# A cast moved from VectorE to ScalarE, and fewer DMA semaphores, in a linear-attention and mixture-of-experts layer

## The diff under test

The cast of the normalised chunk from X to Y1B, ahead of the expert phase, goes from VectorE to ScalarE. The GpSimd queue takes turns among six DMA semaphores instead of eight, and the SyncE queue among three instead of four.

```diff
         self.dmalanes = {"gpsimd": ["dGP0", "dGP1", "dGP2", "dGP3",
-                                    "dGP4", "dGP5", "dGP6", "dGP7"],
-                         "sync": ["dSP0", "dSP1", "dSP2", "dSP3"],
+                                    "dGP4", "dGP5"],
+                         "sync": ["dSP0", "dSP1", "dSP2"],
                          "scalar": ["dACT0"]}
...
-                P.op("vector", [bY1c[mc]], [bXc[mc]],
-                     lambda m=mc: V.tensor_copy(Y1v[:, m, :],
-                                                Xv[:, m, 0:HALF]))
+                P.op("scalar", [bY1c[mc]], [bXc[mc]],
+                     lambda m=mc: S.activation(Y1v[:, m, :], Xv[:, m, 0:HALF],
+                                               AF.Copy))
```

More of the change, by code:

```diff
@@ L211, in build_nc @@
                   "dGP0", "dGP1", "dGP2", "dGP3", "dGP4", "dGP5",
-                  "dGP6", "dGP7", "dSP0", "dSP1", "dSP2", "dSP3", "dACT0"):
+                  "dSP0", "dSP1", "dSP2", "dACT0"):
             sems[s] = st.enter_context(nc.semaphore(s))
@@ L670, in build_nc @@
         P.barrier_wait("sync", [(s, P.count[s])
-                                for s in ("dSP0", "dSP1", "dSP2", "dSP3")])
+                                for s in ("dSP0", "dSP1", "dSP2")])
         P.barrier_wait("gpsimd", [(s, P.count[s])
-                                  for s in ("dGP0", "dGP1", "dGP2", "dGP3",
-                                            "dGP4", "dGP5", "dGP6", "dGP7")])
+                                  for s in ("dGP0", "dGP1", "dGP2",
+                                            "dGP3", "dGP4", "dGP5")])
         P.barrier_wait("scalar", [("dACT0", P.count["dACT0"])])
```

## The program it belongs to

```python
xx = jnp.pad(x, ((0, 0), (1, 0), (0, 0)))[:, :-1]          # previous token
xk = x * time_mix_k + xx * (1 - time_mix_k)                # xv, xr alike
k, v, r = proj(xk, Wk), proj(xv, Wv), proj(xr, Wr)         # 1024 x 1024
state = kv_t + decay * state                               # scan over tokens
o = r_t * (time_first * kv_t + state)
x = layernorm(x + layernorm(out) @ Wo.T)

scores = sigmoid(x @ gate_w.T)                             # 8 experts, best 2
for e in range(8):
    h = square(relu((x * w_t[:, None]) @ wu[e].T))         # 1024 -> 2048
    acc = acc + h @ wd[e].T                                # 2048 -> 1024
x = layernorm(x + acc)
```

## Baseline

| | |
|---|---|
| time, median of 2 (range) | 2610.01 us (2608.21 to 2611.82) |
| time of the profiled execution | 2611.16 us |
| its span, slowest core (of 2603.1 to 2609.6) | 2609.6 us |
| mean granted TensorE clock, each core | 0.919 to 0.921 |
| TensorE matmuls, busy | 2212.6 us, 85% |
| VectorE / ScalarE / GpSimd, busy | 974.6 / 383.6 / 360.1 us |
| share of the chain of waits: TensorE / VectorE / DMA | 78% / 11% / 5% |
| ScalarE, 128x1024 to bf16 (line 594), mean | 1023 ns |

### Profiler output for the unedited kernel

One profiled execution on the slowest core, in us unless ns is written; L12 is line 12 of the kernel. 1 busy time (PEld: TensorE's weight loads), 2 busy tenths in 40 slices (PEclk: granted clock), 3 DMA queues, 4 the chain that ended last, 5 costly groups with the idle time before them and its releaser, 6 DMA issues.

```text
span 2609.6 us, 25200 instructions; the slowest of 8 cores (2603.1 to 2609.6 us)
## 1 busy us (share of the span) xinstructions
PE 2212.6 (85%) x9712; PEld 954.0 (37%) x9712; DVE 974.6 (37%) x1086; ACT 383.6 (15%) x380; POOL 360.1 (14%) x245
## 2 busy tenths in 40 slices
PE   0468749999999999999925865899999999999993
PEld 0123203444444444444302321344444444444440
DVE  1367553222322222332374955322223322223224
ACT  0111101111111111111301110111111111111121
POOL 0121000202112020220011100020202202021200
PEclk9779759999999999999957976899999999999995
DMA  7316102464463654536049512236545364644601
GB/s 149 48 20 96 19 15 33 68 94 65 65 97 44 97 78 73 77 53 105 5 57 214 79 25 33 33 44 98 78 71 78 52 97 66 96 65 65 97 1 64
DMA packets 84116, 177.21 MB, mean 68 GB/s; under 512 B 1824, under 2 KB 2976, under 8 KB 84000
## 3 DMA queue, kind: packets, MB, share of 16 engines
q0 software_dynamic: 79632, 158.61, 40.7%
q1 hardware_dynamic: 4368, 16.99, 2.1%
HBM read 325.81 MB, written 8.39 MB: 128 GB/s over the span
## 4 chain that ended last, share of the span: by engine, by line
PE 78%; DVE 11%; DMA 5%; issue 3%; ACT 2%; DVEq 0%; POOL 0%; ACTq 0%; POOLq 0%; SPq 0%
PE U L289 77%; DMA KV<-xT 4%; DMA out<-A 1%; DVE A L417 1%; DVE B L374 1%; DVE X L482 1%; DVE A L642 1%; PE U L500 1%; ACT TR L594 1%; DVE X L478 1%; DVE A L638 1%; DVE D L369 1%; DVE BR L374 0%; DVE B L598 0%; DVE B L456 0%
## 5 line engine op out<-in xcount | busy, mean ns | idle before, releaser
L289 PE MATMUL U<-B,W 128*128 128x512 bf16 x7040 | 1553.5, 382 | 213.7 <-DVE B L374 120.6
L289 PEld LDWEIGHTS U<-B,W 128*128 128x128 bf16 x7040 | 690.5, 98 | 1078.1 <-issue 264.9
L612 DVE TENSOR_TENSOR X<-U,X 128x1024 f32<-128x1024 f32 x256 | 313.5, 1225 | 559.1 <-PE U L289 559.1
L289 PE MATMUL U<-BR,W 128*128 128x512 bf16 x2304 | 505.4, 381 | 10.8 <-DVE B L437 9.7
L594 ACT ACTIVATE TR<-U 128x1024 bf16<-128x1024 f32 x256 | 262.0, 1023 | 1527.6 <-PE U L289 1527.6
L289 PEld LDWEIGHTS U<-BR,W 128*128 128x128 bf16 x2304 | 223.9, 98 | 290.7 <-issue 28.5
L564 POOL TENSOR_TENSOR B<-Y1B,WBt 128x1024 bf16<-128x1024 bf16 x112 | 233.7, 2116 | 413.3 <-PE U L289 413.3
L598 DVE TENSOR_TENSOR B<-TR 128x1024 bf16<-128x1024 bf16 x128 | 88.7, 693 | 364.6 <-ACT TR L594 364.6
L598 DVE TENSOR_TENSOR BR<-TR 128x1024 bf16<-128x1024 bf16 x128 | 88.6, 692 | 362.7 <-ACT TR L594 362.7
L281 POOL DMA_DIRECT2D W<-wdT x32 | 28.9, 902 | 655.6 <-PE U L289 655.6
L281 POOL DMA_DIRECT2D W<-wuT x32 | 28.0, 875 | 636.4 <-PE U L289 636.4
(11 more groups left out here) (80 smaller groups left out, 574.0 us busy)
## 6 DMA issues: line engine op xcount, KB each, us to landing
W<-wuT POOLq DMA_DIRECT2D x32, 2048.0 KB, 19.4
W<-wdT POOLq DMA_DIRECT2D x32, 2048.0 KB, 18.1
X<-xT SPq DMA_DIRECT2D x4, 2048.0 KB, 23.7
out<-A SPq DMA_DIRECT2D x4, 2048.0 KB, 10.6
KV<-xT POOLq DMA_DIRECT2D x24, 256.2 KB, 3.9
W<-wkT POOLq DMA_DIRECT2D x2, 2048.0 KB, 25.6
W<-wvT POOLq DMA_DIRECT2D x2, 2048.0 KB, 40.8
W<-wrT POOLq DMA_DIRECT2D x2, 2048.0 KB, 34.3
```

The lines of the kernel that those rows point to most:

```text
L289: T.matmul(U[u][0:m_, n * 512:n * 512 + r.shape[-1]], l, r, start=st_, stop=sp))
L612: lambda c2=cc, p_=pr: V.tensor_tensor(Xv[:, c2, 0:HALF], U[p_][:, 0:HALF], Xv[:, c2, 0:HALF], ALU.add))
```

## Timing with the edit

Faster: a run takes 0.52% less time than it did.

| | before | after |
|---|---|---|
| time, median | 2612.16 us (13 runs) | 2598.66 us (14 runs) |
| ratio, 95% interval | | 0.9948 [0.9937, 0.9959] |
| time of the profiled execution | 2611.16 us | 2597.72 us |
| its span | 2609.6 us | 2596.2 us |
| mean granted TensorE clock, each core | 0.919 to 0.921 | 0.924 to 0.925 |

The kernel is faster by 0.52%, some 13.5 us. Single executions took up to 2991 us before and 2649 us after, with cores of a die at a lower granted clock; the ratio leaves these out.

A forecast was written before the change was run, and what follows sets the result against it. The prediction took TensorE to bound the expert phases, but VectorE the gate's chunk row where the change acts. Taking casts out of that row was to gain 14 x 0.80 = 11 us, giving 2599.5 us, range 2596 to 2606.

The forecast's parts named there:

- The mechanism: Gate, once per half: VectorE prepares eight chunks in strict sequence; work leaving it between chunks one and eight shortens time.
- a sum of 11 us: VectorE's chunk row: seven of eight casts removed in two halves, 14 x 0.80 = 11 us gained.
- the casts on ScalarE end well before the sigmoid: Gate: ScalarE idles, needs about 1.05 us per cast, and ends some 1 us after the last chunk.
- Nothing was expected of them: Prologue loads: fewer DMA semaphores add waits, but the loads already wait for VectorE; no effect.
- The gate's last stretch of 9.55 us stays: Gate, after the eighth chunk: TensorE's last stretch of 18 matmuls keeps its 9.55 us.
- the strongest way to a slower kernel: Gate's last stretch: TensorE's clock stays slow, 16.7 us instead of 9.55, 14 us in two halves; about 2613 us.

## Looking back

### Why the prediction was right, and which term was off

The forecast was 2599.5 us; measured were 2598.66 us. The mechanism was right and carried most of the gain, one term of the sum was too small, and part of the closeness is luck. The forecast took off 10.5 us, by a sum of 11 us, from the 2610.0 us that two executions of the kernel before had given. Thirteen executions gave 2612.16 us, so the gain is some 13.5 us (ratio 0.9948 [0.9937, 0.9959]): the 3 us that were missing in the gain were mostly made up by a start that stood 2.2 us too low.

**The main cause.** VectorE subtracts, multiplies and casts chunk by chunk, and the gate's last stretch of matmuls (eighth chunk and second half of the tokens) waits for the eighth chunk. The cast stood in VectorE's order between the multiply of one chunk and the subtraction of the next. Out of that place, the period per chunk fell from 3.26 to 2.46 us, and the gate's last stretch starts 5.56 us sooner in the first half and 5.55 us in the second: 11.1 us. With the cast alone changed the kernel took 2598.53 us, ratio 0.9949 [0.9932, 0.9966]: all of the gain, within that interval.

**The sum of that step.** The prediction took seven of the eight casts in each half, since the eighth lies behind the last multiply, at 0.80 us each, not at the 0.69 us that a cast lasts: 14 x 0.80 = 11 us. The 0.80 came from two starts of the timeline before, 1.94 us from multiply to next subtraction, and 1.14 us between two operations that don't depend on each other. After the change these are 1.15 us apart, so the cast's price was 0.79 us. That is more than a cast's own step of 0.61 us, as a wait goes with it: the cast, which reads what the multiply writes, starts 1.33 us after the multiply, and the subtraction, which doesn't, 1.15 us after it. With the casts put behind the eighth chunk, the first cast, which does not read what that last multiply writes, also starts 1.15 us after it; so it is the dependence and not the kind of operation.

**ScalarE.** The prediction said that the casts on ScalarE end well before the sigmoid, which follows the gate's matmuls. They do, by 7 us. But ScalarE is not needed for the gain: with the casts left on VectorE and put behind the eighth chunk, the kernel took 2598.32 us, with VectorE as busy as before (973.1 us against 974.6). After the change VectorE is idle for 10.5 us behind its last multiply, until the sigmoid is done, and put there the casts take 4.90 us of it. The Trainium skill, page "Perfetto Trace Analysis", section "Optimizing Scalar/DVE Operations", says that an operation which both engines can do is faster on VectorE where that has a fast mode, and that moving it to ScalarE may pay when VectorE is saturated. As to the first half, a cast took 0.69 us on VectorE and 1.06 us on ScalarE; whether VectorE was in a fast mode no run here shows. As to the second, here a change of order on VectorE did the same.

**The semaphores.** Nothing was expected of them, because the loads already wait for VectorE, long after the weights queued ahead of them have landed. The row that was shown has only the wait; the trace has the weights issued at 100.83 us landing 18.0 us later, 7 us ahead of the third load at 125.82. With six and three semaphores alone the kernel took 2611.07 us, ratio 0.9997 [0.9987, 1.0008]. An effect of 0.1% either way can't be excluded by this, but in the trace the eight loads ahead of the second half go out within 29.38 us, against 29.74 us before, and from VectorE's first subtraction to its first addition in the expert phase the two halves add up to 192.0 us, against 191.9 us before (mean of eight cores).

**The step that was off.** "The gate's last stretch of 9.55 us stays" (the 18 matmuls that run once the eighth chunk is there) was wrong. After the change that stretch took 7.88 us in the first half and 8.97 us in the second on the slowest core, since the clock rose earlier. The prediction had the clock only as the strongest way to a slower kernel, in which the stretch would stay slow to its end, for 16.7 us; the clock moved the other way. It was taken as something apart from the change, though a shorter period with the same matmuls means that TensorE idles less (0.60 instead of 1.39 us per chunk, as long as the matmuls are slow). This term is 1.64 + 0.65 = 2.3 us on the slowest core when the expert phase runs, and 11.1 + 2.3 makes the 13.4 us between the two spans; on the mean of the eight cores it is some 2.1 of the 13.2 us by which the way from the first subtraction to the first addition of the expert phase got shorter. That less idle time on TensorE is enough was shown with VectorE left as it was: two additional matmuls per chunk moved the rise of the clock to the third chunk, and the last stretch took 7.88 us. The Trainium skill, page "TensorE: Matmul & The Clock Gate", section "Part 1: The HAM clock gate", says that the clock is throttled by default and that activity of the matmul array releases it; the traces agree, with a granted clock of 0.50 through the row of chunks before and of 0.87 through the same row, at the same period, with the additional matmuls in it.

How much of such a gain of clock lasts depends on the clock behind it. In the run with additional matmuls 1.67 us of the first half became 0.62 us by the long run of expert matmuls: the clock had fallen again when the next work came (granted clock 0.50 against 0.68 in the first 3 us of a run of 121 expert matmuls, which took 27.91 us against 27.20). The traces of all eight cores leave 1.3 us in the two halves; the time, ratio 0.9995 [0.9984, 1.0006], does not tell that from nothing.

### What to carry to other kernels

Where a consumer waits for the last of a row of chunks, look at the producer's program order: every operation in it that the consumer doesn't need, down to a cast of 0.69 us, is paid once per chunk, by the difference of two starts in the timeline and not by its own duration. Putting it behind the last chunk of the row may do as much as giving it to another engine. And when a row gets denser, ask what that does to TensorE's clock in the stretch behind it, which can add to the gain (here some 2.1 of 13.2 us) or be lost again behind it.

### What was not expected of the hardware

The clock of TensorE rose in the midst of a row that still had an idle gap in every chunk. In the kernel after, with 0.60 us idle before matmuls of 1.86 us per chunk, the granted clock was 0.64 in the row, and the fifth chunk took 1.02 us. The clock also fell back: behind that chunk TensorE idled 1.45 us, and the sixth took 1.85 us again. In the run with the casts left on VectorE behind the eighth chunk, the chunk at 347.17 took 1.02 us, and the one at 352.10 took 1.87 us again.

The length of the gap alone does not decide this. In the run with two additional matmuls per chunk TensorE idled 1.81 us before each chunk once the clock was up, longer than the 1.39 us at which it stayed slow before the change, and the clock stayed up to the end of the gate. There each chunk also had more work; what decides is left open here.

The same program came out at two levels: the gate's matmuls took 19.5 to 19.6 us or 20.9 us per half over the eight cores of one execution. The two differ in when the clock rose for the second time: in the first half, core 7 had it up for the whole last stretch (granted clock 1.00), while core 0 had 0.51 in the first 2.3 us of that stretch and 1.00 in the rest.
